# A four-layer gated decoder on one core: a longer lead in the fp4 feed-forward, work moved between stages, and products with zeros

**Profiler page.** How to read it: one execution, slowest core, us unless ns; L and a number is a source line. 1 busy time by engine, 2 the same in 40 slices (tenths; PEclk the granted TensorE clock), 3 DMA queues, 4 the chain that set the end, 5 groups by cost and what they waited for, 6 DMA issues and landing times.

```text
span 903.8 us, 13407 instructions
## 1 busy us (share of the span) xinstructions
PE 786.9 (87%) x4668; PEld 594.8 (66%) x4668; DVE 541.4 (60%) x1188; ACT 305.0 (34%) x528; POOL 247.1 (27%) x148
## 2 busy tenths in 40 slices
PE   5899797899989999769999997799997689738997
PEld 3667586444568866558888885688885233326886
DVE  5576885677576563335565566655555578566554
ACT  1234222555523202234343433333331266513331
POOL 2505332300144317032222221344440100014441
PEclk9999999899979999969999999899998799957999
DMA  9601157000232100161111001222211000002210
GB/s 326 175 1 52 40 84 103 1 2 3 92 88 70 41 1 18 35 244 36 59 47 46 12 0 37 70 87 87 87 36 70 1 2 2 2 23 70 87 52 24
DMA packets 23133, 52.26 MB, mean 58 GB/s; under 512 B 3251, under 2 KB 7731, under 8 KB 23091
## 3 DMA queue, kind: packets, MB, share of 16 engines
q1 hardware_dynamic: 23091, 51.71, 20.5%
HBM read 49.01 MB, written 2.49 MB: 57 GB/s over the span
## 4 chain that ended last, share of the span: by engine, by line
PE 71%; DVE 16%; issue 5%; ACT 3%; DMA 2%; POOL 2%; SPq 1%; DVEq 0%; ACTq 0%; POOLq 0%
PE ps L959 19%; PE ps L968 10%; PE ps L1921 3%; PE ps L1884 3%; PE ps L1910 2%; PE ps L1302 2%; PE ps L1314 2%; PE ps L1837 2%; PE ps L1365 2%; PE ps L1839 2%; PE ps L1838 2%; PE ps L1622 2%; PE ps L1345 2%; PE ps L1627 1%; PE ps L946 1%
## 5 line engine op out<-in xcount | busy, mean ns | idle before, releaser
L1963 POOL TENSOR_TENSOR l2a_w_rest<-l2a_w,l2a_w_top 128x1536 fp32r<-128x1536 f32 (+1 forms) x16 | 37.9, 2378 | 117.4 <-ACT l2a_w_top L1989 112.4
L1057 POOL TENSOR_TENSOR l2f_w_rest<-slots,l2f_w_top 128x768 fp32r<-128x768 f32 x25 | 52.5, 2102 | 63.6 <-ACT l2f_w_top L1003 51.6
L1450 DVE TENSOR_REDUCE l3x_top<-ps 128x1 f32<-128x512 f32 x64 | 43.3, 689 | 15.5 <-PE ps L1314 15.3
L1450 DVE TENSOR_REDUCE l1x_top<-ps 128x1 f32<-128x384 f32 x64 | 39.1, 622 | 16.7 <-PE ps L1318 16.5
L1057 POOL TENSOR_TENSOR l0f_w_rest<-slots,l0f_w_top 128x768 fp32r<-128x768 f32 x16 | 31.7, 1994 | 49.7 <-ACT l0f_w_top L1003 49.7
L403 PE MATMUL ps<-ident,h 128*128 128x128 f32 x80 | 15.8, 356 | 33.1 <-DVE h L366 30.3
L959 PE MATMUL ps<-h_top,l2f_w_top 128*128 128x512 f32 x100 | 44.2, 442 | 0.0
L1057 POOL TENSOR_TENSOR l3f_w_rest<-slots,l3f_w_top 128x768 fp32r<-128x768 f32 x16 | 33.0, 2068 | 37.2 <-ACT l3f_w_top L1003 35.7
L1107 DVE TENSOR_TENSOR l2f_acted<-l2f_acted,ps 128x512 f32<-128x512 f32 x25 | 17.2, 687 | 43.1 <-PE ps L959 43.1
L2073 DVE COPY l_kT<-ps 128x384 f32<-128x384 f32 x32 | 16.3, 552 | 42.3 <-PE ps L1896 42.3
L959 PE MATMUL ps<-h_rest,l2f_w_top 128*128 128x512 f32 x100 | 40.0, 400 | 0.0
(11 more groups left out here) (486 smaller groups left out, 2413.4 us busy)
## 6 DMA issues: line engine op xcount, KB each, us to landing
slots<-in_moe_w SPq DMA_DIRECT2D x55, 384.0 KB, 3.1
l2a_w<-in_l2a_w SPq DMA_DIRECT2D x8, 768.0 KB, 4.4
k_stack<-in_fp_w SPq DMA_DIRECT2D x8, 384.0 KB, 11.9
k_stack<-l0x_k_bounce SPq DMA_DIRECT2D x12, 256.0 KB
l2a_w<-in_l2a_w SPq DMA_DIRECT2D x8, 256.0 KB, 3.0
z<-in_fp_s SPq DMA_DIRECT2D x4, 384.0 KB
k_stack<-in_fp_s SPq DMA_DIRECT2D x4, 384.0 KB
l0x_k_bounce<-l0x_k_parts SPq DMA_DIRECT2D x3, 512.0 KB, 4.8
```

Source lines behind the costliest of these rows:

```text
L1057: nc.gpsimd.tensor_tensor(w_rest[:, slot, :], slots[:, slot, :], w_top[:, slot, :], ALU.subtract)\
L1450: V.tensor_reduce(top[:, 2 * b + half, h:h + 1], ps[:, bank, 0:width], AX.X, ALU.max)\
L1963: nc.gpsimd.tensor_tensor(w_rest[:, slot, lo:hi], w[:, slot, lo:hi], w_top[:, slot, lo:hi], ALU.subtract).then_inc(cut.sem, 2)
```

**Old kernel.**

| what | value |
|---|---|
| median of 3 runs | 901.05 us (901.03 to 903.02) |
| the profiled execution's own time | 905.89 us |
| its span | 903.8 us |
| TensorE matmul busy | 786.9 us, 87% of the span |
| VectorE busy | 541.4 us, 60% |
| ScalarE busy | 305.0 us, 34% |
| GpSimd busy | 247.1 us, 27% |
| TensorE on the chain that ended last | 71% |
| VectorE on that chain | 16% |

**Task.**

```python
    x = x + jnp.tanh(g_xattn[0]) * _L0_xattn_ref(_layernorm(x, axis=-1), ...)
    x = x + jnp.tanh(g_ffn[0]) * _L0_ffn_ref(_layernorm(x, axis=-1), ...)
    x = x + jnp.tanh(g_xattn[1]) * _L1_xattn_ref(_layernorm(x, axis=-1), ctx_2048, ctx_2048)
    x = x + jnp.tanh(g_ffn[1]) * _L1_ffn_ref(_layernorm(x, axis=-1), ...)
    x = x + jnp.tanh(g_xattn[2]) * _L2_xattn_ref(_layernorm(x, axis=-1), ctx_2048, ctx_2048, ...)
    x = x + jnp.tanh(g_ffn[2]) * _L2_ffn_ref(_layernorm(x, axis=-1), ...)
    x = x + jnp.tanh(g_xattn[3]) * _L3_xattn_ref(_layernorm(x, axis=-1), ctx_2048, ctx_2048, ...)
    x = x + jnp.tanh(g_ffn[3]) * _L3_ffn_ref(_layernorm(x, axis=-1), ...)

    # _L0_ffn_ref
        Wg = dequant_nvfp4(gate_W_packed, gate_scales)
        Wu = dequant_nvfp4(up_W_packed, up_scales)
        Wd = dequant_nvfp4(down_W_packed, down_scales)
        gate = jnp.einsum('th,nh->tn', xt, Wg)
        up = jnp.einsum('th,nh->tn', xt, Wu)
        gelu = jnp.tanh(0.7978845608028654 * (gate + 0.044715 * gate ** 3)) * gate * 0.5 + gate * 0.5
        inter = gelu * up
        out = jnp.einsum('tn,hn->th', inter, Wd)
```

**Change tried.** The fp4 feed-forward gets three pairs of PSUM banks instead of two and runs two tiles ahead; its tile loop is written out instead of looped. ScalarE rounds the hidden tile, VectorE multiplies and takes the remainder. Of the eight weight blocks seven are now decoded in the first attention, in pieces between its own steps, and the eighth one step per tile in the loop; the first dequantisations stand in the attention and in the norm. The values of layer 2's context move from the first feed-forward to the attention behind it, around its norm's transposes. Self-attention's first weights are loaded when the linear attention's mixing is done, not when x is, and GpSimd takes their remainder before the norm's root. In three places TensorE multiplies zeros into a free bank: 20 times at the start, 20 and 10 times around the norm of the third layer's output projection, 24 times ahead of the last feed-forward.

```diff
+def keep_busy(nc, c, bank, times):
+    for _ in range(times):
+        nc.tensor.matmul(c.ps[:, bank, :], c.zero_bf[:, 0:P], c.zero_bf[:], start=True, stop=True,
+                         skip_group_check=True)
...
# decode() cut into decode_step(0..3); dequantize() moved out of ffn_stage
...
     def vector(self, dve):
+    def vector(self, dve, beside_root=None, beside_turn=None):
...
+        if beside_root is not None:
+            beside_root()
         dve.wait_ge(self.rstd_ready.sem, self.rstd_ready.at(1))
...
+        if beside_turn is not None:
+            beside_turn()
         dve.wait_ge(self.turned.sem, self.turned.at(1))
...
# l0_attention, TensorE
+            pe.wait_ge(c.zeroed.sem, c.zeroed.at(9))
+            keep_busy(nc, c, 7, 20)
             pe.wait_ge(c.masks.sem, c.masks.at(5))
             norm.tensor(pe)
# l0_attention, VectorE
+            decode(nc, dve, c, 2, 0, 2)
...
             maximum(0)
+            decode(nc, dve, c, 2, 2, 3)
             maximum(1)
             keep_turned(0)
+            decode(nc, dve, c, 2, 3, 4)
+            decode(nc, dve, c, 3, 0, 1)
             keep_turned(1)
-            decode(nc, dve, c, 2)
+            decode(nc, dve, c, 3, 1, 4)
             maximum(2)
             maximum(3)
-            decode(nc, dve, c, 3)
+            decode(nc, dve, c, 4)
             keep_mixed(0)
...
-            decode(nc, dve, c, 4)
             decode(nc, dve, c, 5)
+            decode(nc, dve, c, 6)
             keep_mixed(1)
+            dequantize(nc, dve, c, 0, 0)
             add(2)
# ffn_stage, TensorE
             if context is not None:
-                context.keys(pe)
+                context.keys(pe, 0, 3)
+            if last:
+                keep_busy(nc, c, 6, 24)
             norm.tensor(pe, wait=False)
             if context is not None:
-                context.values(pe)
+                context.keys(pe, 3, 4)
...
+                bank = GATE_UP[j % 3] if fp4 else GATE_UP[slot % 2]
+                ahead = 3 if fp4 else 2
...
+            if fp4:
+                for j in range(2, J):
+                    gate_up(j, j % SLOTS)
+                    down(j - 2, (j - 2) % SLOTS)
+                down(J - 2, (J - 2) % SLOTS)
# ffn_stage, ScalarE
+            def keep_top(j):
+                act.wait_ge(multiplied.sem, multiplied.at(j + 1))
+                if j >= 2:
+                    act.wait_ge(downed.sem, downed.at(j - 1))
+                nc.scalar.copy(hid_top[:, j % 2, :], hidden[:, j % 2, :]).then_inc(topped.sem, 1)
             def step(j, phase):
                 activate(j, phase)
+                if fp4:
+                    keep_top(j)
                 cut(j + 3, (phase + 3) % SLOTS)
# ffn_stage, VectorE (fp4)
-                norm.vector(dve)
-                for i in range(2):
-                    dequantize(i, 0)
-                    dequantize(i, 1)
+                norm.vector(dve, lambda: dequantize(nc, dve, c, 0, 1), lambda: dequantize(nc, dve, c, 1, 0))
+                dequantize(nc, dve, c, 1, 1)
                 for j in range(J):
-                    combine(j, j % 2)
-                    if j in (2, 4):
-                        decode(nc, dve, c, 5 + j // 2)
+                    multiply(j)
                     if j // 2 + 2 < 8:
-                        dequantize(j // 2 + 2, j % 2)
+                        dequantize(nc, dve, c, j // 2 + 2, j % 2, rest_ready)
+                    if 3 <= j < 7:
+                        decode_step(nc, dve, c, 7, j - 3)
+                    remainder(j)
# small_head_attention, TensorE
-            if norm is not None:
-                norm.tensor(pe)
+            if beside is not None:
+                c.l2_context.values(pe, 0, 2)
+                norm.tensor(pe, wait=False)
+                c.l2_context.values(pe, 2, 4)
...
+            if beside is not None:
+                pe.wait_ge(c.l2_context.kept.sem, c.l2_context.kept.at(8))
             stack(0)
# l2_self_attention, the DMA queue and GpSimd
-            c.x_ready(sp)
+            sp.wait_ge(c.l2_mixed.sem, c.l2_mixed.at(B))
...
+            rest(0, 0, 0, QKV, qkv_top, qkv_cut)
             norm.gpsimd(pool)
             pool.wait_ge(norm.normed.sem, norm.normed.at(TT))
-            rest(0, 0, 0, QKV, qkv_top, qkv_cut)
# l3_output, TensorE
-            norm.tensor(pe)
+            keep_busy(nc, c, 2, 20)
+            norm.tensor(pe, wait=False)
+            keep_busy(nc, c, 2, 10)
+            norm.ready(pe)
```

More of the change, by code:

```diff
@@ L154, in place_in_sums @@
                          start=False, stop=True, skip_group_check=True)
+def keep_busy(nc, c, bank, times):
+    for _ in range(times):
+        nc.tensor.matmul(c.ps[:, bank, :], c.zero_bf[:, 0:P], c.zero_bf[:], start=True, stop=True,
+                         skip_group_check=True)
 def setup_stage(nc, c, d):
     zeroed, block = c.role("zeroed", 9), c.block
+    c.zeroed = zeroed
     if True:
@@ L224, in load_scales, with decode_step @@
         .then_inc(c.scales_loaded[i % 2].sem, 16)
[L227 to L240, removed]
+def decode_step(nc, dve, c, i, step):
+    V, own, first, second, w = nc.vector, c.own, c.spread, c.z_words, c.codes[i]
+    if step == 0:
+        dve.wait_ge(c.packed_loaded[i].sem, c.packed_loaded[i].at(16))
+        settle(dve, own, V.tensor_scalar(first, w, 0xF0, 12, ALU.bitwise_and, ALU.logical_shift_left))
+    elif step == 1:
+        settle(dve, own, V.scalar_tensor_tensor(out=second, in0=w, scalar=0xF, in1=first, op0=ALU.bitwise_and,
+                                                op1=ALU.bitwise_or))
+    elif step == 2:
+        settle(dve, own, V.scalar_tensor_tensor(out=first, in0=second, scalar=3, in1=second, op0=ALU.logical_shift_left,
+                                                op1=ALU.bitwise_or))
+    else:
+        V.tensor_scalar(w, first, 9, 0x8E008E00 - (1 << 32), ALU.logical_shift_left, ALU.bitwise_and)\
+            .then_inc(c.coded.sem, 1)
+        dve.wait_ge(c.coded.sem, c.coded.at(i + 1))
@@ new lines, in decode, with dequantize @@
+def decode(nc, dve, c, i, first=0, end=4):
+    for step in range(first, end):
+        decode_step(nc, dve, c, i, step)
+def dequantize(nc, dve, c, i, h, rest_ready=None):
+    V, own = nc.vector, c.own
+    if h == 0:
+        dve.wait_ge(c.scales_loaded[i % 2].sem, c.scales_loaded[i % 2].at(16 * (i // 2 + 1)))
+        if i >= 2:
+            dve.wait_ge(rest_ready.sem, rest_ready.at(2 * i - 2))
+    half = c.codes[i].bitcast(F16).rearrange("p (n h) -> p h n", h=2)
+    pair, sc = c.slots[:, 2 * (i % 2):2 * (i % 2) + 2, :], c.scales[i % 2]
+    own.up(V.tensor_tensor(
+        pair[:, :, 256 * h:256 * h + 256], half[:, h, 0:512].rearrange("p (s n) -> p s n", s=2),
+        sc[:, 0:512].rearrange("p (s n) -> p s n", s=2), ALU.mult))
+    V.tensor_tensor(pair[:, h, 512:768], half[:, h, 512:768], sc[:, 512:768], ALU.mult)\
+        .then_inc(c.dequantized.sem, 1)
@@ L312, in gpsimd_cut @@
                                          ALU.subtract).then_inc(self.cut_ready.sem, 1)
-    def vector(self, dve):
+    def vector(self, dve, beside_root=None, beside_turn=None):
         V, own, src, dst = self.nc.vector, self.own, self.src, self.dst
@@ L877, in ffn_stage @@
         gated, upped, acted, hidden_ready = sem("gated", J), sem("upped", J), sem("acted", J), sem("hidden_ready", J)
-        downed, multiplied = sem("downed", J - 1), sem("multiplied", 3 * J)
+        downed, multiplied = sem("downed", J - 1), sem("multiplied", J if fp4 else 3 * J)
+        topped = sem("hid_topped", J if fp4 else 0)
         seen_first = name in ("l0", "l2")
@@ L884, in ffn_stage @@
         if fp4:
-            dequantized = sem("dequantized", 16)
+            dequantized = c.dequantized
         else:
@@ L892, in ffn_stage, with bank_of @@
             sel_loaded = sem("sel_loaded", 16)
+        GATE_UP = (0, 2, 6)
+        def bank_of(j, phase):
+            return GATE_UP[j % 3] if fp4 else GATE_UP[phase % 2]
         def later(j, first):
@@ L899, in ffn_stage @@
         routed = None if fp4 else sem("routed", J)
-        context = context(sem) if context is not None else None
+        if context is not None:
+            context = c.l2_context = context(sem)
         beside = beside() if beside is not None else None
@@ L927, in _ @@
             if context is not None:
-                context.keys(pe)
+                context.keys(pe, 0, 3)
+            if last:
+                keep_busy(nc, c, 6, 24)
             norm.tensor(pe, wait=False)
             if context is not None:
-                context.values(pe)
+                context.keys(pe, 3, 4)
             if beside is not None:
                 pe.wait_ge(beside.kept.sem, beside.kept.at(3))
+            if context is not None:
+                pe.wait_ge(context.kept.sem, context.kept.at(4))
             place_in_sums(nc, c, 4, c.ident[:], c.x)
@@ L949, in gate_up @@
             def gate_up(j, slot):
[L950 to L953, removed]
```

(94 more changed lines are left out.)

**Effect.** The kernel now needs 1.3% less time.

The changed kernel takes 891.02 us (median of four runs, 886.61 to 893.42), the kernel before 902.03 us beside it: a ratio of 0.9871, 95% interval 0.9847 to 0.9895. That is 11 us less; the forecast was 886, between 878 and 894. The profiled execution took 890.91 us with a span of 889.1 us. That of before took 905.89 us, 3.9 us above the median beside it, so the two spans, 14.7 us apart, overstate the gain.

The account below looks back on a forecast made before the run. The prediction took TensorE, with its waits for VectorE in the first feed-forward, to set the time. Minus 9.4, minus 5.9, plus 1.5, plus 1.5 and minus 3 made minus 15.3 us of 901.05: about 886 us, between 878 and 894.

Parts of the forecast that it names:

- The loop: First feed-forward's sixteen tiles, 81.1 us: of 13.4 us of waits about 4 should stay, minus 9.4 us.
- three means: In the first feed-forward's loop: rounding on ScalarE, decoding taken out, one more tile of lead; together minus 9.4 us.
- The values' move: Later linear attention's values, 6.91 us ahead of the loop, move into the next attention, costing 1 us: minus 5.9 us.
- The decode moved into the first attention: First attention: the decode, with one dequantisation, fills VectorE's waits but not all, plus 1.5 us.
- Self-attention: Self-attention's start: weights land sooner, but GpSimd's first remainder delays the norm's root and products wait for the norm, plus 1.5 us.
- The zeros: Three places: products with zeros buy TensorE clock but also stand ahead of transposes, together minus 3 us.
- The way to slower: Scales' wait stays, first attention grows some 5 us, 74 cold zeros delay transposes 15 us: about 908 us; slower had 0.05.

**Why the forecast held, and which term was mis-sized.**

**The main cause.** The kernel fell from 902.0 to 891.0 us because the tile loop of the fp4 feed-forward shrank from 81.1 to 70.6 us and the values of a later stage's context left TensorE's way ahead of it (5.6 us), while the first attention gave 7.7 us back. In the loop TensorE had waited 10.7 us in seven places for VectorE's remainder of the hidden tile, and now waits 0.7 us for it. Within the loop the largest single piece is VectorE's decoding of weight blocks: with two blocks decoded whole in the loop again it took 77.6 us. Two tiles of lead and ScalarE's rounding are worth 5.4 us together, and neither alone matters: the loop took 70.5 us with one tile of lead, 71.3 us with the rounding on VectorE, 76.0 us with both undone. That the whole 10.5 us is decodes, lead and rounding was not tried in a kernel with all three undone, and the first dequantisations, which moved ahead of the loop too, were not put back.

**The loop, forecast at minus 9.4 us, measured minus 10.5.** The step held: 13.4 us of waits on VectorE, of which about 4 would stay, for the start, the end and perhaps the scales of the last weights, which queue behind copies of keys. About 2.9 us stayed (70.6 less 67.7 us of products): TensorE waited 1.4 us near the start for GpSimd's remainder of the weights and 0.7 us behind those scales, for which VectorE waited 2.2 us. In the kernel with two blocks decoded in the loop again the copies started 4.9 us further into it, the scales landed 7.1 us further into it, and the loop grew by 7.0 us. The forecast named three means in one breath; of them the longer lead, taken alone, was idle once ScalarE did the rounding.

**The values' move, forecast at minus 5.9 us, measured minus 5.2.** The stretch ahead of the loop fell from 16.9 to 11.3 us, and the one from the loop to the next attention's first products grew from 8.3 to 8.7 us. TensorE then entered that attention at a granted clock of 1.00 (152.8 to 160.0 us) where it had been 0.76 (162.4 to 170.0 us), and its way to the third layer's key products fell from 75.4 to 73.9 us. The forecast had not counted those 1.6 us. All of this is read from the two traces; no kernel had the values alone put back.

**The decode moved into the first attention, forecast at plus 1.5 us, measured plus 7.7.** This is the mis-sized term. The forecast took the decode steps to fill VectorE's waits, "but not all", and counted with nothing that would lengthen a step. From the end of the projections to the attention's end it took 32.1 us before and 39.8 after. Where the steps now stand, GpSimd splits the keys, and three of them took 3.52, 2.53 and 3.64 us, where steps of their kind take 0.55 to 0.96 us elsewhere, with the softmax's maxima behind them on the same engine: the second maximum began 11.2 us behind the projections in place of 5.2, which is 6.0 of the 7.7 us. TensorE, left waiting, then ran at a granted clock of 0.84 in place of 1.00. With the two blocks decoded behind the split, none of the work removed, the attention ended at 56.69 us in place of 62.22, at a granted clock of 1.00 in the stretch that had grown, and the kernel took 886.49 us. So the place of the steps is 5.2 of the 7.7 us; what the other 2.5 us are stays open. In three other kernels with the same attention it ended 1.3 to 1.6 us later still. The Trainium skill says under "SBUF — State Buffer", section "Who interferes with whom", that a VectorE instruction with two inputs in SBUF contends with a GpSimd instruction that reads SBUF, that one in a two-port mode contends with GpSimd as well, and that whichever issues first has the shared ports for its whole instruction while the other is blocked. The trace agrees: the step that began 0.96 us into a subtraction of 4.07 us ended 0.41 us after it, while a maximum that reads PSUM took its usual 0.96 us beside another one. The loop has the same: VectorE's remainder that began at 124.12, 0.11 us into a GpSimd subtraction of 1.90 us, took 2.33 us in place of 0.68.

**Self-attention, forecast at plus 1.5 us, measured plus 0.8.** The mechanism held: the weights land sooner, but the norm's root must wait for GpSimd's first remainder, and the products for the norm. GpSimd took that remainder ahead of the root, and the first product came 13.0 us behind the stage before in place of 11.2. The forecast had split the 8.10 us of three remainders evenly, 2.7 us each; the first, of 1536 columns, took 3.42 us. A microsecond was caught up again by the time the residual x is put into the output's banks (22.8 us behind the stage before, now 23.6). Loading the weights sooner shows no gain, since the norm ended last; neither half of this edit was tried alone.

**The zeros, forecast at minus 3 us, measured minus 2.0 to minus 3.3.** By the trace of a kernel without them they give 1.1 us in the first projections and 0.9 us around the last norms; that kernel's median is 3.3 us above, with overlapping intervals. They took TensorE from a granted clock of 0.50 to 1.00 around the norm ahead of the third layer's output projection, but 24 of them ahead of the last feed-forward did not hold it: TensorE idled 2.3 us for the router's weights, and the next two tiles' products took 8.45 us in place of 7.24.

**The way to slower came in part.** It wanted the wait for the scales to stay, the first attention to grow by a whole decode, some 5 us, and 74 zeros at 0.4 us each to hold back transposes for 15 us. The attention did grow, by 7.7 us, though for another reason than a decode's length, and VectorE did wait 2.2 us for the scales. The zeros did not do it: they ran 0.43 us apart at the start and held the transposes back there only, from 8.43 to 9.99 us, and the twenty ahead of the norm of the third layer's output took 4.48 us, 0.22 each.

**The sum.** By stages: minus 1.6 (first projections), plus 7.7, minus 5.2, minus 10.5, minus 1.6 (the next attention's clock), plus 0.8 and minus 0.9 (last norms) make minus 11.3 us, against 11.0 between the medians. That closeness proves less than it seems: the two traces from which most of the stages are read are 14.7 us apart. Of the rest 2.5 us lie between the norm of layer 1's feed-forward and the next one, 91.6 us before and 89.1 after, where the forecast has no term and the six kernels made from the changed one took 89.1 to 90.5 us. The forecast's minus 15.3 us erred by 6.2 us in the one term; that the sum was only 4.0 us off, and the time within the range, is partly luck, since the 1.6 us of clock behind the moved values had not been foreseen and the loop gave 1.1 us more.

**What to carry to other kernels.**

Work that is moved into an engine's idle time must be priced beside what the other engines do there: look up the timeline of VectorE and GpSimd together before a step without haste is put ahead of one with haste. Where two remedies address one wait, test each undone alone and both undone together; one of them may do nothing. A transfer that a loop needs soon is better not queued behind bulk copies that nothing needs yet; no run here tried the other order.

**What the runs showed of the hardware.**

VectorE's integer steps on SBUF stood still while GpSimd worked on SBUF, 3.52 us in place of 0.56 beside a subtraction, and reductions from PSUM did not (0.96 us either way). How long they stood varied with when they met it: the same first step took 1.10 to 4.44 us in six kernels with the same code there. Twenty products of zeros took 7.29 us at the start of the kernel and 4.48 us where TensorE had just worked; after 2.3 us without work products of 512 columns came 0.43 us apart again, at the lower of the two clock levels (1.2 GHz), and 0.23 us apart, at the upper (2.4 GHz), from 810.7 us on. Scales of 384 KB, issued 6.2 to 7.8 us after six copies of keys of 256 KB each in the same queue, landed 21.1 to 23.3 us after those copies were issued.
